# Statistics by row group and logit terms between the chunks at the start; four key buffers and late place searches in the last layer

## The edit

There are three parts. At the start the loads of `x`, logit inputs and adjacency chunks are interleaved in one queue, the loads of raw tiles on ScalarE's queue come later, and the mean and the inverse deviation are computed for each group of eight row tiles alone. All eight logit blocks stand between the chunks of block 0; f1 is computed as columns (eight products with one moving column per block, into columns of one PSUM bank that is read once), where before it was a full 128 x 512 product whose diagonal VectorE picked out and summed. The copy of the weight products `v_rep` is made by ScalarE, and masks 0 and 1 come after chunks 3 and 4. In the last layer there are four key buffers for two (two of them are tables that are free by then). In the last group of eight row tiles the searches for the places of the last four tiles come after the distances, and TensorE starts the last products one key copy earlier. The gathers of the last eight row tiles wait for the places.

```diff
--- before.py
+++ after.py
@@ -59,6 +59,7 @@
 LAST_OF = [max(k for k in range(NU) if UNITS[k][1] == i) for i in range(NB)]
 BESIDE = {0: 0, 1: 1, 3: 2, 4: 3, 6: 4, 7: 5}
 TOP = 4
+KB = 4
 GB = 8
 EPS = 1e-5
 TINY = 2.0 ** -62
@@ -147,7 +148,7 @@
 
         zT = Q[:, 0:4096]
         sq_parts = Q[:, 4096:6144].bitcast(BF16)
-        keys = [Q[:, 6144:10240], Q[:, 10240:14336]]
+        keys = [Q[:, 6144:10240], Q[:, 10240:14336], Gb_flat, f2_bc[:, :]]
         ones = Q[:, 14336:14464]
         pick = Q[:, 14464:14528].bitcast(BF16)
         z_st = [Q[:, 14528:14656], Q[:, 14656:14784]]
@@ -230,8 +231,8 @@
 
         s_bn, s_stat, s_rstd, s_pool = sem("s_bn"), sem("s_stat"), sem("s_rstd"), sem("s_pool")
         s_h, s_turned, s_ht, s_gmm, s_g = (sem(n) for n in ("s_h", "s_turned", "s_ht", "s_gmm", "s_g"))
-        wf_ok, s_vmm, s_v, f2_mm, f2_ok, f1_mm, f1_pick, f1_sum = (
-            sem(n) for n in ("wf_ok", "s_vmm", "s_v", "f2_mm", "f2_ok", "f1_mm", "f1_pick", "f1_sum"))
+        wf_ok, s_vmm, s_v, f2_mm, f2_ok, f1_mm, f1_ok = (
+            sem(n) for n in ("wf_ok", "s_vmm", "s_v", "f2_mm", "f2_ok", "f1_mm", "f1_ok"))
 
 
 
@@ -289,8 +290,8 @@
 
         @block.sync
         def _(sp):
-            for i in range(4):
-                sp.dma_start(X[:, 8 * i:8 * i + 8, :], x_rows[:, 8 * i:8 * i + 8, :]).then_inc(x_ld[i], 16)
+            def load_x(i):
+                sp.dma_start(X[:, GT * i:GT * (i + 1), :], x_rows[:, GT * i:GT * (i + 1), :]).then_inc(x_ld[i], 16)
 
             def load_inl(b):
                 sp.dma_start(inl[b % 4], inlT_v[:, :, b * BW:(b + 1) * BW]).then_inc(inl_in[b % 4], 16)
@@ -309,16 +310,24 @@
                 sp.wait_ge(used[0], n + 1)
                 sp.wait_ge(deg_add, b * DADDS + 2 * c + 1)
 
-            for b in range(4):
-                load_inl(b)
-            for n in range(STREAMS):
-                load_stream(n)
-            for b in range(4, NB):
-                sp.wait_ge(f1_mm, b - 3)
-                load_inl(b)
+            load_x(0)
+            load_x(1)
+            load_stream(0)
+            load_x(2)
+            load_inl(0)
+            load_stream(1)
+            load_x(3)
+            load_inl(1)
+            load_stream(2)
+            load_inl(2)
+            load_stream(3)
+            load_inl(3)
             for n in range(STREAMS, NB * NC):
                 stream_slot_free(n - STREAMS)
                 load_stream(n)
+                if n < NB:
+                    sp.wait_ge(f1_mm, n - 3)
+                    load_inl(n)
                 if n == NC + STREAMS:
                     sp.wait_ge(f2_ok, NB)
                     sp.dma_start(f2_row.unsqueeze(0), f2_bc[0:1, :]).then_inc(f2_moved, 16)
@@ -364,19 +373,21 @@
                 mm = nc.tensor.matmul(bank(6)[:, 2 * e * P:2 * (e + 1) * P], Wf[:, e * P:(e + 1) * P], wf_rep,
                                       start=True, stop=True)
             mm.then_inc(s_vmm, 1)
-            pe.wait_ge(s_v, 1)
 
             def logit_terms(b):
                 pe.wait_ge(inl_in[b % 4], 16 * (b // 4 + 1))
                 if b:
                     pe.wait_ge(f2_ok, b)
+                else:
+                    pe.wait_ge(s_v, 1)
                 for e in range(2):
                     mm = nc.tensor.matmul(bank(6), v_rep[:, e, 0, :], inl[b % 4][:, e, :], start=e == 0, stop=e == 1)
                 mm.then_inc(f2_mm, 1)
-                if b:
-                    pe.wait_ge(f1_pick, b)
-                for e in range(2):
-                    mm = nc.tensor.matmul(bank(7), v_rep[:, e, 1, :], inl[b % 4][:, e, :], start=e == 0, stop=e == 1)
+                for k in range(BT):
+                    for e in range(2):
+                        mm = nc.tensor.matmul(bank(7)[:, b * BT + k:b * BT + k + 1],
+                                              inl[b % 4][:, e, k * P:(k + 1) * P], v_rep[:, e, 1, 0:1],
+                                              start=e == 0, stop=e == 1)
                 mm.then_inc(f1_mm, 1)
 
             def turn_first(b):
@@ -474,7 +485,7 @@
                 if b:
                     pe.wait_ge(g_ok[0], b)
                 else:
-                    pe.wait_ge(f1_pick, NB)
+                    pe.wait_ge(f1_ok, 1)
                 for k in range(BT):
                     mm = nc.tensor.matmul(epi01[:, k:k + 1], dsum[:, k * P:(k + 1) * P], one_c, start=True, stop=True)
                 mm.then_inc(deg_mm, 1)
@@ -488,8 +499,6 @@
                     pe.wait_ge(x_new[1], i)
                 turn_result(1, i)
 
-            for b in range(4):
-                logit_terms(b)
             pe.wait_ge(par_in, 12 * 16)
             turn_first(0)
             turn_first(1)
@@ -501,8 +510,7 @@
                 stream_chunk(0, c)
                 if c + AHEAD < NC:
                     first_table(c + AHEAD)
-                if c >= 4:
-                    logit_terms(c)
+                logit_terms(c)
 
             for b in range(1, NB):
                 for c in range(NC):
@@ -642,7 +650,7 @@
                 pe.wait_ge(o_sum, b)
                 turn_result(4, b)
 
-            pe.wait_ge(key_ok, 2 * NT)
+            pe.wait_ge(key_ok, 2 * NT - 1)
             stream(0, 4, Ga, slot, landed(1), {},
                    wait_table=lambda c: pe.wait_ge(g4s_ok, CT * c // GT + 1))
             with pe.Fori(1, NB) as b:
@@ -668,13 +676,10 @@
                 act.dma_start(raw_of(k).rearrange("p (t i) -> p t i", t=CT),
                               adjT_v[:, CT * c:CT * (c + 1), i * BW:(i + 1) * BW]).then_inc(raw_in[k % RAWS], 16)
 
-            for k in range(RAWS):
-                load_raw(k)
-
             act.wait_ge(consts, 3)
-            act.wait_ge(s_rstd, 1)
 
             def rows0(b):
+                act.wait_ge(s_rstd, b * BT // GT + 1)
                 if b >= 2:
                     act.wait_ge(s_turned, b - 1)
                 for k in range(BT):
@@ -689,9 +694,13 @@
 
             rows0(0)
             rows0(1)
+            act.wait_ge(s_vmm, 1)
+            nc.scalar.activation(v_rep, bank(6).rearrange("p (e w d) -> p e w d", e=2, w=2), ACT.Copy).then_inc(s_v, 1)
             for b in range(2, NB):
                 turned0(b - 2)
                 rows0(b)
+                if b - 2 < RAWS:
+                    load_raw(b - 2)
             turned0(NB - 2)
             turned0(NB - 1)
 
@@ -720,8 +729,6 @@
                 act.wait_ge(used[0], b * NC + NC)
                 if b:
                     act.wait_ge(g_mm[0], b)
-                else:
-                    act.wait_ge(f1_sum, NB)
                 nc.scalar.activation(yT[:, :], bank(0), ACT.Relu, bias=b0_c).then_inc(acc_copied[0], 1)
 
             def inverse(k):
@@ -854,7 +861,7 @@
 
             def copy_keys(r, u, first=False):
                 if not first:
-                    act.wait_ge(i8_ok, r - 1)
+                    act.wait_ge(i8_ok, r - (KB - 1))
                 for h in range(2):
                     act.wait_ge(key_mm, 2 * r + (h + 1))
                     nc.scalar.activation(keys[u][:, 2048 * h:2048 * (h + 1)], bank(4 * h, 4),
@@ -876,7 +883,7 @@
             def keys_group(g):
                 for k in range(GT):
                     r = g * GT + k
-                    copy_keys(r, k % 2, first=isinstance(r, int) and r < 2)
+                    copy_keys(r, k % KB, first=isinstance(r, int) and r < KB)
                     if not (isinstance(r, int) and r + 2 >= NT):
                         stage_z(r + 2, k % 2)
                     if k == 2 and not (isinstance(g, int) and g == 0):
@@ -916,32 +923,33 @@
         def _(dve):
 
             def first_stats(i):
+                g = slice(GT * i, GT * (i + 1))
                 dve.wait_ge(x_ld[i], 16)
-                for t in range(8 * i, 8 * i + 8):
+                for t in range(GT * i, GT * (i + 1)):
                     op = nc.vector.bn_stats(st0[:, t, :], X[:, t, :])
                 op.then_inc(s_bn, 1)
+                dve.wait_ge(s_bn, i + 1)
+                nc.vector.tensor_tensor(mean0[:, g], st0[:, g, 1], st0[:, g, 4], ALU.add).then_inc(s_stat, 1)
+                nc.vector.tensor_tensor(tmp0[:, g], st0[:, g, 1], st0[:, g, 4], ALU.subtract).then_inc(s_stat, 1)
+                nc.vector.tensor_tensor(var0[:, g], st0[:, g, 2], st0[:, g, 5], ALU.add).then_inc(s_stat, 1)
+                dve.wait_ge(s_stat, 7 * i + 3)
+                nc.vector.tensor_scalar(mean0[:, g], mean0[:, g], -0.5, None, ALU.mult).then_inc(s_stat, 1)
+                nc.vector.scalar_tensor_tensor(tmp0[:, g], tmp0[:, g], 0.25, tmp0[:, g],
+                                               ALU.mult, ALU.mult).then_inc(s_stat, 1)
+                dve.wait_ge(s_stat, 7 * i + 5)
+                nc.vector.scalar_tensor_tensor(var0[:, g], var0[:, g], 1.0 / P, tmp0[:, g],
+                                               ALU.mult, ALU.add).then_inc(s_stat, 1)
+                dve.wait_ge(s_stat, 7 * i + 6)
```

(89 more changed lines are left out.)

## What the kernel has to compute

```python
def reference(x, adj, ...):
    h = relu(layernorm(x)); x = x + relu(concat(h, adj @ h) @ W0.T + b0)
    h = relu(layernorm(x)); x = x + S @ (h @ W1 + B)          # S = exp(-(1/adj - 1/mu)^2 / (2 sigma^2)) where adj < 0.5, off the diagonal
    h = relu(layernorm(x))
    f1, f2 = (inlayer2 @ W.T) @ w2 + b2, (inlayer2 @ W.T) @ w3 + b3
    x = x + softmax(leaky_relu(adj * (f1[:, None] + f2[None, :]), 0.01) + where(adj > 0, 0, -1e9)) @ h
    h = relu(layernorm(x))
    z = leaky_relu(lap_mul(adj, h) @ W1 + b1, 0.1)            # lap_mul: rows and columns scaled by 1/sqrt(row sum)
    d2 = max(|z_i|^2 + |z_j|^2 - 2 z_i z_j, 0)
    S = exp(-sqrt(d2 + 1e-10) / 2), the 4 largest of each row kept, else 0
    x = x + lap_mul(S + adj, h) @ W2 + b2
```

## The kernel as it stood

| what | us |
|---|---|
| time, median of 3 (lowest to highest) | 1864.78 (1863.48 to 1865.47) |
| the profiled execution, its own time | 1863.71 |
| span of its profile | 1862.0 |
| TensorE busy in the span | 1679.2 (90%) |
| VectorE busy | 1322.0 (71%) |
| ScalarE busy | 1010.7 (54%) |
| GpSimd busy | 305.7 (16%) |
| search for values, L1188, 32 times, mean of one | 4.410 |
| search for places, L1190, 32 times, mean of one | 4.419 |
| TensorE in 0 to 51 us, busy | 24.62, clock 0.90 |
| DMA share in 135 to 160 us | 0.97 |
| TensorE in 135 to 160 us, busy | 18.59, clock 0.80 |
| TensorE in 1700 to 1800 us, busy | 100.00, DMA share 1.03 |

### One profiled run, no edit

One profiled execution on the slowest core, in us unless ns is written; L12 is line 12 of the kernel. 1 busy time (PEld: TensorE's weight loads), 2 busy tenths in 40 slices (PEclk: granted clock), 3 DMA queues, 4 the chain that ended last, 5 costly groups with the idle time before them and its releaser, 6 DMA issues.

```text
span 1862.0 us, 16307 instructions
## 1 busy us (share of the span) xinstructions
PE 1679.2 (90%) x5636; PEld 941.9 (51%) x5636; DVE 1322.0 (71%) x1259; ACT 1010.7 (54%) x809; POOL 305.7 (16%) x235
## 2 busy tenths in 40 slices
PE   4988999999885688888888899999899999989998
PEld 2544444444332577777777754444344443434443
DVE  4698887888888999999999513121399999923322
ACT  1598888887998888888988610000144444400000
POOL 1000000000212101211202221000001011057770
PEclk8989999999998799899988999999899999999999
DMA  9579888888562343344443479988300000089994
GB/s 316 192 264 316 278 290 276 275 293 285 176 210 90 119 153 141 142 163 159 147 147 147 171 222 306 289 271 281 126 0 0 11 1 11 19 270 361 363 358 139
DMA packets 158569, 362.06 MB, mean 194 GB/s; under 512 B 8481, under 2 KB 17569, under 8 KB 154289
## 3 DMA queue, kind: packets, MB, share of 16 engines
q1 hardware_dynamic: 112466, 276.86, 42.9%
q10 hardware_dynamic: 40176, 69.74, 11.3%
q0 software_dynamic: 5872, 14.75, 2.4%
HBM read 355.01 MB, written 6.31 MB: 194 GB/s over the span
## 4 chain that ended last, share of the span: by engine, by line
PE 55%; DVE 19%; issue 13%; ACT 10%; DMA 1%; POOL 1%; ACTq 1%; DVEq 0%; POOLq 0%
PE ps L435 22%; PE ps L409 10%; PE ps L422 10%; DVE work L1188 8%; PE ps L551 3%; PE ps L543 3%; ACT adj_ring L782 3%; DVE work L1190 2%; DVE adj_ring L1112 2%; DVE adj_ring L1109 2%; ACT work_small L778 2%; ACT work L792 1%; ACT work L778 1%; PE ps L467 1%; DMA adj_ring<-in_adjT 1%
## 5 line engine op out<-in xcount | busy, mean ns | idle before, releaser
L629 PE MATMUL ps<-work 128*128 128x512 f32 x512 | 266.0, 601 | 10.7 <-ACT work L852 4.7
L409 PE MATMUL ps<-adj_ring,table_a 128*128 128x512 f32 x512 | 232.8, 601 | 2.2 <-DMA adj_ring<-in_adjT 2.2
L435 PE MATMUL ps<-adj_ring,table_a 128*128 128x512 f32 x512 | 224.1, 598 | 8.5 <-ACT table_a L873 6.5
L551 PE MATMUL ps<-work,table_a 128*128 128x256 f32 x1024 | 228.4, 382 | 2.9 <-ACT table_a L704 2.9
L543 PE MATMUL ps<-ident,adj_ring 128*128 128x128 f32 x1024 | 148.5, 307 | 91.1 <-ACT adj_ring L782 54.5
L435 PE MATMUL ps<-adj_ring,table_b 128*128 128x512 f32 x512 | 223.5, 593 | 1.6 <-POOL work L1288 1.6
L551 PEld LDWEIGHTS ps<-work,table_a 128*128 128x128 f32 x1024 | 193.8, 192 | 28.6 <-ACT table_a L704 3.1
L860 ACT ACTIVATE work<-ps 128x2048 f32<-128x2048 f32 x64 | 119.6, 1877 | 157.9 <-DVE work L1190 111.4
L422 PE MATMUL ps<-work,table_b 128*128 128x512 f32 x432 | 200.9, 613 | 0.5 <-ACT work L748 0.5
L543 PEld LDWEIGHTS ps<-ident,adj_ring 128*128 128x128 f32 x1024 | 132.7, 158 | 106.9 <-ACT adj_ring L782 58.1
L1258 POOL TENSOR_TENSOR small<-small,columns 128x4 f32<-128x4 f32 x16 | 57.8, 3614 | 655.7 <-DVE small L992 655.7
(11 more groups left out here) (162 smaller groups left out, 2067.5 us busy)
## 6 DMA issues: line engine op xcount, KB each, us to landing
adj_ring<-in_adjT SPq DMA_DIRECT2D x192, 1024.0 KB, 6.4
adj_ring<-in_adjT ACTq DMA_DIRECT2D x64, 1024.0 KB, 5.4
adj_ring<-in_adj SPq DMA_DIRECT2D x32, 2048.0 KB, 7.7
work<-in_inlT SPq DMA_DIRECT2D x8, 512.0 KB, 9.6
x_feat<-in_x SPq DMA_DIRECT2D x4, 512.0 KB, 7.5
f_bc<-f_row SPq DMA_DIRECT2D x1, 2048.0 KB
table_plain<-h_stage POOLq DMA_DIRECT2D x8, 256.0 KB, 4.0
table_a<-table_plain POOLq DMA_DIRECT2D x1, 2048.0 KB, 13.4
```

The source lines that it names most:

```text
L409: mm = nc.tensor.matmul(bank(0), Ga[:, CT * c + k, :], A[:, n % STREAMS, k * BW:(k + 1) * BW], start=False, stop=c == NC - 1 and k == CT - 1)
L435: mm = nc.tensor.matmul(acc(b), G[:, CT * c + k, :], src(c, k), start=(c == 0 and k == 0), stop=(c == NC - 1 and k == CT - 1))
L551: mm = nc.tensor.matmul(acc(g, h * 256, 256), Ga[:, j, :], src[:, j - NT // 2 * part, :], start=j == 0, stop=j == NT - 1)
L629: nc.tensor.matmul(bank(j), z_st[u], zT[:, j * BW:(j + 1) * BW], start=True, stop=False)
```

## A guess before measuring

Long middle stages, limited by TensorE or by VectorE with ScalarE, only start earlier; the gain lies at the two ends: 1865 - 15 (beginning) - 18 (last layer) = 1832 us; predicted 1831 us, range 1818 to 1843.

## On the chip

Faster: a run takes 1.7% less time than it did.

The changed kernel takes 1832.44 us (median; 1831.52 to 1833.92), the kernel before, run beside it, 1865.12 us. The ratio is 0.9826 with a 95% interval of 0.9809 to 0.9843: 32.7 us less.

A forecast was written before the change was run, and what follows sets the result against it.

The forecast's parts named there:

- Both mechanisms: Beginning: earlier first adjacency product, 15 us; last layer: distances before four searches for places, 18 us.
- The last layer, forecast 18 us: End: last distances come 17.7 us earlier, TensorE finishes near 1609 us and is continuous from 1632 us; 18 us off.
- more buffers don't speed VectorE: Key stage: VectorE sets the pace, 4.42 us for values and as much for places, 8.97 a row, whatever the buffers.
- six ready chunks: Last layer: TensorE finishes keys near 1609 us; these chunks fill 20.6 us of the time to 1632.
- The beginning, forecast 15 us: Start of the kernel: 15 us gained where TensorE becomes the limit, at 151 us in the kernel before.
- The term that was mis-sized is the first: Beginning: first adjacency product near 25 us instead of 51, 26 earlier, with parameters landing at 18.5 us.
- The second term: Block 0: four logit blocks, twice 1.72 us each, move behind the first product, so about 13 us are paid back.
- The third term: Beginning: VectorE loses 1.4 us of picking and summing per logit block; no separate total gain stated.
- The way to a slower kernel that I named: First block runs against DMA, 0.97 busy before 160 us; gathers hold up final sums until 1870 us; slower 0.02.
- my estimate of 4: Beginning: GpSimd's power for a group of eight tiles costs perhaps 4 us of its present 5.45.

## Review

### Why the prediction was right

The forecast was 1831 us (1818 to 1843) and the time is 1832.44 us. The main cause of the gain is the last layer: there the distances no longer wait for the last four searches for places, and TensorE's last two chunks, which wait for the chain behind the distances, resume earlier. With the last layer as before and the new beginning kept, the kernel took 1854.5 us, so 22.1 of the 32.7 us are the last layer's. The beginning brings the other 10.6. Both mechanisms were forecast. That the sum came within 1.4 us is luck in part: the beginning was put 4.4 us too high (15 for 10.6) and the last layer 4.1 us too low (18 for 22.1), and the two errors cancel. Each of these shares is known to some 3 us.

**The last layer, forecast 18 us.** The step was: the last distances come before four searches for places, and the chain of power, sums and scaling behind them, 12 us long, releases TensorE's last two chunks earlier, after which TensorE is continuous to the end. The changed kernel's trace shows just this: the chain takes 11.97 us as before (1611.1 to 1623.1 us), and it starts 19.5 us earlier beyond what the beginning gave. Four searches of 4.42 us are 17.7 of them. Of the other 1.8 us 0.8 arose before the last group of eight tiles (219.8 us from the first search for values to the first of that group, 220.6 before), and some 1.0 are the gaps around the searches that went. What the sum put at nothing is the restart. TensorE had stood idle for 6.5 us before those two chunks; now it waits 1.5 us. These are the stretches of the kernel before around its restart at 1650.2 us (stretch, length, then busy time and count of TensorE, its weight loads, VectorE, ScalarE, GpSimd, then the granted clock, DMA share, GB/s),

```profile
1643.70:1650.20 6.50, 0.00 (x0) 0.01 (x1) 0.00 (x0) 2.67 (x9) 2.39 (x5) 0.89 0.71 240
1650.20:1653.00 2.80, 2.77 (x4) 1.25 (x5) 0.00 (x0) 0.00 (x0) 0.93 (x1) 0.50 0.22 66
1653.00:1656.00 3.00, 3.00 (x6) 1.21 (x4) 0.00 (x0) 0.00 (x0) 0.98 (x1) 0.56 0.39 113
1656.00:1659.00 3.00, 3.00 (x8) 1.33 (x7) 0.00 (x0) 0.00 (x0) 2.09 (x4) 1.00 0.43 98
```

and of the changed one around 1623.1 us:

```profile
1621.60:1623.10 1.50, 0.04 (x1) 0.03 (x1) 1.50 (x1) 1.36 (x5) 0.00 (x0) 1.00 1.04 374
1623.10:1626.00 2.90, 2.90 (x7) 1.41 (x8) 2.90 (x3) 0.00 (x0) 0.93 (x1) 1.00 0.99 303
```

Behind the 6.5 us of idleness the clock was 0.50 of full speed, 1.2 of 2.4 GHz, and the same products took 16.67 us; behind the short wait it stayed at 1.00 and they took 13.97. That is 2.7 us, as much as 2.8 us at 0.50 and 3.0 us at 0.56 cost, and the forecast left it out although the lower clock could have been read from the kernel before. The Trainium skill says of this, in "TensorE: Matmul & The Clock Gate", Part 1, that "the default state is throttled, and activity releases the throttle"; by that rule the restart begins at half clock, and the trace agrees.

**Buffers and late searches need each other.** The forecast said that more buffers don't speed VectorE, and that TensorE could finish the keys early enough to have its six ready chunks done by the time the scaled table comes. Both hold. With four buffers and the searches in their old order the kernel took 1855.8 us, no less than with two (1854.5), though TensorE started the last products 16 us earlier: it then stood for 21 us in front of the last two chunks. With both changes the six ready chunks end at 1621.6 us, 1.5 us ahead of the scaled table. With two buffers and two late searches it took 1844.0 us, 10.5 us of the 22.1: there the last key copy waits for a buffer and TensorE's ten chunks behind it are the chain. The place of a value is searched by an instruction of its own, which took 4.42 us beside 4.41 for the values, and the distances read only the values; the Trainium skill tells the same in "Vector Engine (DVE) Microarchitecture Reference", section 3.9, where recovering the positions is a separate pass, and the trace agrees. What those late searches cost is a key buffer each, held until they are done. The earlier start of the last products was in all of these runs but the 1854.5 us one, and wasn't run by itself.

**The beginning, forecast 15 us at the point where TensorE becomes the limit.** The signs were right and the size too large: 11.2 us at 140 us of the trace, 10.6 us in the medians. The forecast was a first product 26 us earlier, 13 us paid back for four logit blocks (two products of 1.72 us each) that move behind it, and so, unsaid, 2 us for VectorE's relief from picking and summing f1. The term that was mis-sized is the first: I had the first product at 25 us, and it came at 28.2, 23 us earlier. The parameters landed at 20.1 us, not at 18.5, and the copies of the first tables wait until VectorE has done the last statistics group at 27.4 us, because the last load of `x` landed at 23.8 us, behind two adjacency chunks. That a power of 8 columns on GpSimd takes 1.67 us, where I had put 4, gave nothing back, since it isn't what TensorE waits for. The second term held: four logit blocks behind the first product cost 4 x 3.40 = 13.6 us, and f1 as columns saves TensorE nothing, 1.68 us for 1.72. 23.1 - 13.6 = 9.5 us would be left. The trace shows 8.5 us at the degree products of block 0 and 11.2 at those of block 1, so block 1 gained 2.7. The third term is about right in its size, but not in block 0, where beside 8 us of TensorE's work for a chunk VectorE has slack for the picking. With picking and summing put back alone the degree products of block 0 came no later (94.1 us for 95.1) and those of block 1 2.2 us later, behind a copy on ScalarE that waits for the last sum; the kernel took 1833.5 us, 1.1 us more, which the medians alone don't tell from nothing.

Behind that point the profiled execution of the changed kernel lost 3.6 of its 11.2 us of lead: 7.6 are left where the key stage, the rows of keys with their searches, begins. 0.9 us of it went at once, when eight products took 5.55 us at a granted clock of 0.62 where they took 4.66 at 0.75 before; the rest goes in later stages and its cause stays open. Three other executions with the same beginning differ there too: the first search for values starts at 1336.7, 1335.1 and 1335.3 us, so up to 1.6 us of it is the spread of executions.

**What the beginning rests on.** With the statistics in one group again and everything else changed the first product came 14.4 us later and the kernel took 1846.3 us, 13.9 more. So the delay of the first product passes on whole, and grouping is worth at least about as much as the whole gain of the beginning: by these two numbers, moving the logit blocks and loads without it would have lost some 3 us (13.9 - 10.6, not run by itself, and no larger than the uncertainty of the two).

**What stays open.** TensorE waits 3.9 us for the one read of f1 at 95 us, which VectorE puts behind a mask and a square. With the read ahead of them the kernel took 1832.1 us, 0.3 less; in that profile block 1 ended where it had (136.6 us), and runs of that kernel spread over 4.6 us, so 0 and 2 us aren't told apart. The way to a slower kernel that I named, transfers short in block 0 or gathers late behind the searches, didn't come: in block 0 TensorE waited for no transfer, only 1.4 us for a table and 3.9 us for the read of f1, and it was busy for all of 1638 to 1800 us with a DMA share of 1.03.

### What to carry to other kernels

In a loop that ends in a serial chain (a power, sums, scaling, then products), look at what the last pass computes and put everything that the chain doesn't read behind it; here four searches of 4.4 us behind the distances gave 22 us (17.7 of the searches themselves, 2.7 of a restart of TensorE that went with them, the rest fixed costs), and I expect nothing of the same order in the passes before, behind which no chain ends the stage (not run). A deferred pass holds its input, so the buffers must grow with it, and the producer must be able to run ahead: four buffers alone gave no gain, and two late searches with two buffers 10.5 us. When work is moved from before a first product to behind it, the gain is the idle time that goes, not the distance by which the product moves: 23 us earlier, 13.6 paid back.

### What the runs showed of the hardware that was not expected

- GpSimd's power: 5.45 us for 128x32 elements, 1.67 us for 128x8 in the first layer, while both kernels show 3.6 us (mean) for 128x4 in later layers, on which my estimate of 4 rested. The kernel before held nearer rows, 1.63 us for 128x8 in the last layer and 1.8 us for 128x4 in another place. The number of elements alone doesn't set it; what does wasn't tried.
- A TensorE restart after 6.5 to 6.7 us of idleness cost 2.7 and 3.0 us over 13.97 (16.67 and 17.00), and after 21 us of idleness 1.8 (15.80): the longer pause was not the dearer one.
- Eight products with one moving column (16 instructions on TensorE) took 1.68 us, as long as the two full 512-column products (1.72) that they replace.
